# Attention layer, opening stage: order of the first weight split, the rotation tables, the identity and one transfer

## Chip, cores and metric
One Trainium2 chip, eight cores, one program on all of them. The metric is the device time of the slowest core in microseconds. Engines: TensorE (PE), VectorE (DVE), ScalarE (ACT), GpSimd (POOL) and SyncE (SP), which only issues transfers here.

## What is computed
One transformer layer on x of 4 x 512 x 256 (float32). Attention with 16 query heads of 128, four key/value heads from a latent of 64, RMS norm and rotation of queries and keys, a top-64 choice of keys from head 0, a soft cap, a distance bias, a gate per head; then layer norm, a feed-forward with ternary weights and a second layer norm.

```python
q = (x @ w_q + b_q).reshape(b, t, HEADS, HEAD_DIM)
kv = (x @ w_down + b_down) @ w_up + b_up
q = _rmsnorm(q, qn_w); k = _rmsnorm(k, kn_w)
q = _apply_rotary(q, emb); k = _apply_rotary(k, emb)
idx = jax.lax.top_k(s, SEL_TOPK)[1]          # s: head 0, first 64 dims, causal
scores = jnp.tanh(scores / SOFTCAP) * SOFTCAP + alibi + amask
y = jnp.einsum('bhqk,bhkd->bhqd', softmax(scores), v)
y = y * sigmoid(y @ gate_w + gate_b)
x = _layernorm(x + y @ w_o + b_o)
x = _layernorm(x + ffn(x))
```

## The kernel before
Each core takes one batch and every second row of it: 256 query rows, all 512 keys. Everything is unrolled, and each engine runs one list of steps in an order written out by hand; a step waits on semaphores, and whatever stands behind it on its engine waits too.

The projections are cut into 13 units: unit 0 is query head 0 (two row blocks), unit 1 the keys of group 0, units 2 and 3 query heads 1 to 3 for one row block each, then for each further group one key unit and two query units. A unit goes this way. TensorE projects it (`project(i)`). ScalarE sums the squares of each block (`measure(i)`, signal `squared`) and, from unit 2, copies it out of PSUM (`copy_unit(i)`). GpSimd makes 1/rms (`mean_square(i)`, `root(i)`, line 1201, four columns for a key unit, three for units 2 and 3). VectorE or GpSimd multiply by the rotation tables (`rotated_sin` twice, line 435; `rotated_cos` once, line 422), add (`rotated_sum`, line 446) and scale (`unit_scaled`, line 454). TensorE turns it (`turn(i)`, line 591), ScalarE stores it (`store_unit(i)`, line 792). VectorE does units 0 and 1 up to their terms and the sum and scale of unit 1; GpSimd does the sum and scale of unit 0, then units 2 to 6, beginning with `rotated_sin(2, 0)`.

The key units need w_up in two parts, since each weight is split into a high and a low half. For the first 128 columns VectorE makes the high half (`up_high`, line 959) and the low half (`up_low`, line 964, into `w_up_lo_bias`); for the other 896 ScalarE makes the high half (its own `up_high`, line 873) and VectorE the low half (`up_low_rest`, line 969). `project(1)` on TensorE waits for the latents (`latent_low` on VectorE, line 953, and `latB_done` from ScalarE), for the bias rows of w_up (`bup_in`) and for `up_high` and `up_low`. `project(4)` and the values wait for `up_low_rest`. `project(0)` waits for the bias rows of the queries (`brow_in`). `project(2)` and `project(3)` wait for query weight piece 1 (`wq_in[1]`), `project(3)` also for the terms of unit 0.

The rotation tables (`rope_tables`) are eight products (`table_rows`, line 947) of the raw cosines and sines (`trig_in`, which lies in the tile `softcapped`) and the norm weights, which TensorE has spread over the partitions (`spread_norms`, after the sign steps `signs(1)` and `signs(3)`). `bf16_identity` (line 974) copies the identity out of `constants` as bf16; it is read by TensorE when it turns the selection masks, long after.

The top-64 choice (`store_selection`, line 983, then `taken`) runs on VectorE after the selection scores, which need `store_unit(0)` and `store_unit(1)`.

On the SP queue the order is: x for the keys with w_down (two transfers), the first 128 columns of w_up, query piece 0 with the query rows of x; then three waits (VectorE's bias parts, two memsets), four bias rows (4 KB to `w_up_lo_bias` and 8 KB to `h_hi_lo`, twice), the rotation input (384 KB); then query piece 1 (384 KB), constants (192 KB), the other columns of w_up (448 KB), query pieces 2 to 4 (512 KB each), and later inputs.

Of the kernel before, what the change touches and what calls it, by code (L numbers as in the profile page):

```python
# [126 lines left out]
def layer_program(nc, x_down, x_wq, rows, w_up, w_o, gate_w, w1, w2, small, norm_w, table, dist, trig, out):  # L127
    with ExitStack() as ctx:
# [82 lines left out]
        trig_in = th_flat[:, 0:(NT + NQT) * HD].rearrange("p (c n h) -> p c n h", c=2, n=NT + NQT)  # L211
# [213 lines left out]
        def rotated_sin(eng, ops, i, c):  # L425

            n = unit_width(i)
            if i < DIRECT:
                eng.wait_ge(squared, i + 1)
            else:  # L430
                eng.wait_ge(copied, i - DIRECT + 1)
            if i >= 2:
                eng.wait_ge(added[i - 2], 1)
            eng.wait_ge(key_tables if UNITS[i][0] == "K" else row_tables, 4)
            ops.tensor_tensor(half_blocks(blocks(rot[:, i % 2, 1, 0:HD * n]), c), half_blocks(blocks(unit_source(i)), 1 - c),  # L435
                              half_blocks(unit_table(i, 1), c), ALU.mult).then_inc(terms_done[i], 1)
# [26 lines left out]
        @block.sync  # L463
        def _(sp):
            for k in range(KD):
                at = slice(k * (T + P), (k + 1) * (T + P))
                sp.dma_start(xkd[:, at], x_down[:, at]).then_inc(xk_in[k], 16)
            sp.dma_start(wup[:, 0:HD], w_up[:, 0:HD]).then_inc(wup_in[0], 16)
            for i in range(5):
                at = slice(KD * TQ + WQ_AT[i] if i else 0, KD * TQ + WQ_AT[i + 1])  # L470
                sp.dma_start(xwq[:, at], x_wq[:, at]).then_inc(wq_in[i], 16)
                if i == 0:
                    sp.wait_ge(bias_split, 1)
                    sp.wait_ge(setup_pool, 3)
                    sp.wait_ge(setup_dve, 2)
                    for part in range(2):
                        sp.dma_start(wB[LATENT + part:LATENT + part + 1, :].bitcast(F32), bhl[:, part, BC:].bitcast(F32)).then_inc(bup_in, 16)
                        sp.dma_start(brow_q[part:part + 1, :].bitcast(F32), bhl[:, part, 0:NQ // P].bitcast(F32)).then_inc(brow_in, 16)
                    sp.dma_start(trig_in.rearrange("p c n h -> p (c n h)"), trig).then_inc(trig_loaded, 16)
                if i == 1:  # L480
                    sp.dma_start(con[:, 0:C_OFFDIAG], table[:, 0:C_OFFDIAG]).then_inc(con_in, 16)
                    sp.dma_start(wup[:, HD:], w_up[:, HD:]).then_inc(wup_in[1], 16)
            for part in range(2):
                sp.dma_start(brow[part:part + 1, :].bitcast(F32), bhl[:, part, NQ // P:BC].bitcast(F32)).then_inc(layer_bias_in, 16)
            sp.dma_start(con[:, C_OFFDIAG:C_END], table[:, C_OFFDIAG:C_END]).then_inc(offdiag_in, 16)
            sp.dma_start(D[:], dist).then_inc(D_in, 16)
            sp.dma_start(gw[:], gate_w).then_inc(gw_in, 16)
            sp.wait_ge(nw_spread, 1)
            sp.dma_start(wo[:], w_o).then_inc(wo_in, 16)
            sp.dma_start(res[:], rows).then_inc(res_in, 16)  # L490

            sp.wait_ge(projected, NU)
            sp.dma_start(wraw[:, 0, :], w1).then_inc(w1_in, 16)
            sp.dma_start(wraw[:, 1, :], w2).then_inc(w2_in, 16)
            for j in range(NQT):
                sp.wait_ge(y_done[j], 1)
                sp.dma_start(out[P * j:P * (j + 1), :], y[:, j, :]).then_inc(y_out, 16)
            sp.wait_ge(y_out, 16 * NQT)
# [419 lines left out]
        def _(dve):  # L918
# [5 lines left out]
            def bias_parts(part):  # L924
                if part == 0:
                    dve.wait_ge(cols_in, 16)
                    nc.vector.tensor_copy(bhl[:, 0, :], braw).then_inc(bias_hi, 1)
                else:
                    dve.wait_ge(bias_hi, 1)
                    nc.vector.tensor_tensor(bhl[:, 1, :], braw, bhl[:, 0, :].bitcast(F32), ALU.subtract).then_inc(bias_split, 1)  # L930

            def signs(w):

                dve.wait_ge(norm_row_in, 16)
                first_ = nrow[:, HD * w:HD * (w + 1)].rearrange("p (a c i) -> p a c i", a=2, c=2)[:, :, 0, :]
                nc.vector.tensor_scalar(first_, first_, -1.0, None, ALU.mult).then_inc(nw_signed, 1)

            def table_rows(at, c):

                first_, n, w, done = {KEY_COS: (0, NT, 2, key_tables), KEY_SIN: (0, NT, 3, key_tables),  # L940
                                      ROW_COS: (NT, NQT, 0, row_tables), ROW_SIN: (NT, NQT, 1, row_tables)}[at]
                dve.wait_ge(nw_spread, 1)
                dve.wait_ge(trig_loaded, 16)
                pairs = trig_in[:, w % 2, first_:first_ + n, :].rearrange("p n (a i) -> p n a i", a=2)
                weights = nw[:, HD * w:HD * (w + 1)].rearrange("p (a c i) -> p a c i", a=2, c=2)
                table_ = rope[:, at:at + n, :].rearrange("p n (a c i) -> p n a c i", a=2, c=2)
                nc.vector.tensor_tensor(table_[:, :, :, c, :], pairs, weights[:, :, c, :].unsqueeze(1).broadcast_to([P, n, 2, HD // 4]),
                                        ALU.mult).then_inc(done, 1)

            def latent_low():  # L950

                dve.wait_ge(lat_hi, 2)
                nc.vector.scalar_tensor_tensor(latA[LATENT:P, :], v_ps[LATENT:P, :], bd[LATENT:P, :], latA[LATENT:P, :].bitcast(F32),
                                               ALU.add, ALU.subtract).then_inc(lat_lo, 1)

            def up_high():

                dve.wait_ge(wup_in[0], 16)
                nc.vector.tensor_copy(wA[:, 0:HD], wup[:, 0:HD]).then_inc(wup_hi, 1)

            def up_low():

                dve.wait_ge(wup_hi, 1)
                nc.vector.tensor_tensor(wB[0:LATENT, 0:HD], wup[0:LATENT, 0:HD], wA[0:LATENT, 0:HD].bitcast(F32), ALU.subtract).then_inc(wup_lo, 1)  # L964
# [6 lines left out]
            def bf16_identity():  # L971

                dve.wait_ge(con_in, 16)
                nc.vector.tensor_copy(identb[:], ident)
# [168 lines left out]
                nc.vector.tensor_tensor(hr[:, f % HSLOTS, 1, :], hf[:, f % HSLOTS, :], hr[:, f % HSLOTS, 0, :].bitcast(F32),  # L1143
                                        ALU.subtract).then_inc(hlo_done, 1)

            bias_parts(0); bias_parts(1); up_high(); signs(1); signs(3); latent_low(); table_rows(KEY_COS, 0)
            table_rows(KEY_COS, 1); table_rows(ROW_COS, 0); up_low(); bf16_identity(); table_rows(KEY_SIN, 0)
            table_rows(ROW_COS, 1); table_rows(ROW_SIN, 0); table_rows(ROW_SIN, 1); rotated_sin(dve, nc.vector, 0, 0)
            rotated_sin(dve, nc.vector, 0, 1); rotated_cos(dve, nc.vector, 0); table_rows(KEY_SIN, 1)
            rotated_sin(dve, nc.vector, 1, 0); rotated_sin(dve, nc.vector, 1, 1); rotated_cos(dve, nc.vector, 1)  # L1150
            up_low_rest(); rotated_sum(dve, nc.vector, 1); unit_scaled(dve, nc.vector, 1); store_selection(0, True)
            taken(0, 0); store_selection(1, False); taken(0, 1); store_selection(1, True); taken(0, 2); taken(1, 0)
            taken(1, 1); taken(0, 3); taken(1, 2); taken(1, 3); taken(0, 4); taken(1, 4); taken(0, 5); taken(1, 5)
            taken(0, 6); taken(1, 6); taken(0, 7); taken(1, 7); taken(0, 8); taken(1, 8); taken(0, 9); taken(0, 10)
            taken(1, 9); taken(1, 10); taken(0, 11); taken(1, 11); taken(0, 12); taken(0, 13); taken(1, 12); taken(0, 14)
            taken(1, 13); taken(1, 14); taken(0, 15); taken(1, 15); not_selected(0); not_selected(1); own_kept(0)
            own_kept(1); distances(0); distances(1); rotated_sin(dve, nc.vector, 8, 0); biased(0)
            rotated_sin(dve, nc.vector, 7, 0); rotated_cos(dve, nc.vector, 7); biased(1); rotated_sin(dve, nc.vector, 7, 1)
            unit_scaled(dve, nc.vector, 6); lower_part(4); lower_part(5); denominators(0); normalise(0)
            rotated_cos(dve, nc.vector, 9); lower_part(6); rotated_sin(dve, nc.vector, 8, 1); biased(2)  # L1160
            rotated_sin(dve, nc.vector, 9, 0); rotated_cos(dve, nc.vector, 8); biased(3); denominators(1); normalise(1)
            rotated_sin(dve, nc.vector, 9, 1); denominators(2); lower_part(7); normalise(2); gated(0)
            rotated_sin(dve, nc.vector, 10, 0); denominators(3); biased(4); rotated_cos(dve, nc.vector, 10); gated(1)
# [133 lines left out]
```

## Time and profile before

| | us |
|---|---|
| median of the runs | 131.56 (131.36 to 133.87, 3 runs) |
| the profiled execution | 131.48 |
| its span on the slowest core (core 5) | 129.3 |
| its span on the fastest core (core 2) | 125.9 |
| PE busy | 117.2 (91%) |
| DVE busy | 92.5 (72%) |
| ACT busy | 75.8 (59%) |
| POOL busy | 65.7 (51%) |

A span runs from the first to the last instruction of a core, so the execution has 2.2 us more around it. In a timeline each row gives the start, the duration, the engine, the line, what is written and read, the count, and in brackets how long the engine stood idle before and what ended that. A row with a count above 1 merges neighbours, and its duration is that of all. Where no core is named, the row is of core 5.

### The profile page before, as it was taken

Reading aid. Unit: us, or ns where it says so; the run is one execution under the profiler, and the core shown is the slowest. Engines: PE = TensorE matmul, PEld = TensorE weight load, DVE = VectorE, ACT = ScalarE, POOL = GpSimd, SP = SyncE. Lnnn points to the kernel's source line nnn. Section 1 sums busy time; section 2 is a strip of 40 time slices with the busy share of each in tenths; the row PEclk is TensorE's granted clock in tenths of the full one; section 3 lists DMA queues with packets and bytes.
Section 4 is the critical chain, followed back from the end, with each engine's and each line's share of the span. In section 5 each row is a group of like instructions: output and inputs, shape, how many; then the busy total and the mean of one; then the engine's idle time right before and its main releaser. Section 6 shows DMA issues by size and latency. Waiting matters only on the chain.

```text
span 129.3 us, 2300 instructions; the slowest of 8 cores (125.9 to 129.3 us)
## 1 busy us (share of the span) xinstructions
PE 117.2 (91%) x713; PEld 98.5 (76%) x713; DVE 92.5 (72%) x236; ACT 75.8 (59%) x226; POOL 65.7 (51%) x74
## 2 busy tenths in 40 slices
PE   6993499799999987999999999999999999999950
PEld 6643467637777565899999999999999989789940
DVE  5220597099999999897977797677926756559872
ACT  4041065787995758769768979658285262516500
POOL 8302049999999994999956347044000040620011
PEclk9999658999999999999999999999999999999999
DMA  3929999998100000980000000000000000000002
GB/s 90 251 31 189 310 311 304 344 324 302 46 3 0 0 0 0 317 332 5 3 0 5 0 3 0 0 5 0 0 0 0 5 0 0 0 0 0 5 0 81
DMA packets 3901, 10.55 MB, mean 82 GB/s; under 512 B 1329, under 2 KB 1969, under 8 KB 3378
## 3 DMA queue, kind: packets, MB, share of 16 engines
q1 hardware_dynamic: 3744, 10.39, 25.9%
q8 instruction: 6, 0.10, 0.3%
q14 instruction: 5, 0.04, 0.1%
q10 hardware_dynamic: 146, 0.03, 0.1%
HBM read 10.12 MB, written 0.26 MB: 80 GB/s over the span
## 4 chain that ended last, share of the span: by engine, by line
PE 53%; POOL 11%; DVE 6%; issue 2%; POOLq 1%; ACT 0%; DVEq 0%
PE psum L503 47%; PE psum L591 3%; POOL rotated L446 3%; POOL rotation_terms L435 3%; PE psum L676 3%; POOL rotation_terms L422 2%; POOL rstd L1201 2%; DVE bn_stats L1102 1%; POOL ln_rstd L1219 1%; DVE softcapped L1031 1%; PE psum L705 1%; DVE rotation_terms L435 1%; DVE qT_hi_lo L1036 0%; DVE rotated L454 0%; DVE rotation_terms L422 0%
## 5 line engine op out<-in xcount | busy, mean ns | idle before, releaser
L503 PE MATMUL psum<-V_and_twos,probs 128*128 128x129 f32 x192 | 24.0, 275 | 0.0
L503 PEld LDWEIGHTS psum<-V_and_twos,probs 128*128 128x128 f32 x192 | 23.4, 192 | 0.7 <-issue 0.2
L446 POOL TENSOR_TENSOR rotated<-rotation_terms 128x512 f32<-128x512 f32 (+2 forms) x12 | 15.7, 1306 | 13.1 <-DVE rotation_terms L435 6.9
L1214 POOL TENSOR_SCALAR rope_tables<-x_queries_T_and_w_q,w_half_scale 128x512 f32<-128x512 f32 x4 | 6.7, 1673 | 25.5 <-DVE w_half_scale L1050 14.1
L770 ACT ACTIVATE squares<-psum 128x128 bf16<-128x128 f32 x48 | 12.9, 303 | 10.5 <-PE psum L503 10.5
L503 PE MATMUL psum<-x_queries_T_and_w_q 128*128 128x512 f32 (+2 forms) x40 | 17.5, 566 | 0.0
L503 PE MATMUL psum<-w_o,y_gated 128*128 128x256 f32 x64 | 16.4, 381 | 0.1
L1201 POOL TENSOR_TENSOR rstd<-mean_squares,minus_half 128x4 f32<-128x4 f32 (+2 forms) x13 | 15.7, 1209 | 0.6
L1031 DVE SCALAR_TENSOR_TENSOR softcapped<-distance,softcapped 128x640 f32<-128x640 f32 x16 | 14.3, 892 | 0.6 <-ACT softcapped L815 0.6
L824 ACT ACTIVATE probs<-softcapped 128x640 f32<-128x640 f32 x16 | 11.8, 738 | 2.5 <-DVE softcapped L1031 2.4
L503 PEld LDWEIGHTS psum<-w_o,y_gated 128*128 128x128 f32 x64 | 11.5, 190 | 1.8 <-DVE y_gated L1093 0.5
L503 PE MATMUL psum<-qT_hi_lo,kT_hi_lo 128*128 128x512 f32 (+3 forms) x72 | 12.8, 326 | 0.0
L503 PEld LDWEIGHTS psum<-qT_hi_lo,kT_hi_lo 128*128 128x128 f32 x72 | 11.2, 188 | 0.9
L503 PEld LDWEIGHTS psum<-x_queries_T_and_w_q 128*128 128x128 f32 x40 | 7.7, 216 | 5.4 <-issue 5.3
L832 ACT ACTIVATE y_T<-psum 128x256 f32<-128x256 f32 x16 | 6.2, 385 | 8.4 <-PE psum L676 8.3
L770 ACT ACTIVATION_READ_ACCUMULATOR squares<-psum 128x1 f32 x48 | 10.8, 234 | 0.0
L503 PEld LDWEIGHTS psum<-ones_square 128*128 128x128 f32 x56 | 8.3, 231 | 2.0 <-DVE ones_square L919 1.0
L503 PE MATMUL psum<-ones_square 128*128 128x128 f32 x56 | 8.8, 321 | 1.0 <-DVE ones_square L919 1.0
L503 PE MATMUL psum<-y_T,gate_w 128*128 128x256 f32 x32 | 9.7, 384 | 0.0
L503 PE MATMUL psum<-w_up_hi_hi,latent_T_hi_lo 128*128 128x128 f32 (+1 forms) x20 | 6.2, 335 | 3.6 <-DVE w_up_lo_bias L964 3.6
L591 PE MATMUL psum<-constants,rotated 128*128 128x128 f32 x48 | 7.6, 277 | 1.6 <-DVE qT_hi_lo L1036 1.0
L998 DVE MATCH_REPLACE8 sel_work<-top,sel_work 128x256 f32<-128x256 f32 (+1 forms) x16 | 8.6, 542 | 0.0
(117 smaller groups left out, 247.3 us busy)
## 6 DMA issues: line engine op xcount, KB each, us to landing
w_o<-in_w_o SPq DMA_DIRECT2D x1, 2048.0 KB, 18.2
x_queries_T_and_w_q<-in_w SPq DMA_DIRECT2D x2, 1024.0 KB, 7.7
x_queries_T_and_w_q<-in_x_wq SPq DMA_DIRECT2D x3, 512.0 KB, 10.5
gate_w<-in_gate_w SPq DMA_DIRECT2D x1, 1024.0 KB, 13.8
x_queries_T_and_w_q<-in_x_wq SPq DMA_DIRECT2D x2, 384.0 KB, 5.6
x_keys_T_and_w_down<-in_x_down SPq DMA_DIRECT2D x2, 320.0 KB, 4.2
w_up_twice<-in_w_up SPq DMA_DIRECT2D x1, 448.0 KB, 8.0
softcapped<-in_trig SPq DMA_DIRECT2D x1, 384.0 KB, 5.3
```

The source lines that it names most:

```text
L435: ops.tensor_tensor(half_blocks(blocks(rot[:, i % 2, 1, 0:HD * n]), c), half_blocks(blocks(unit_source(i)), 1 - c), half_blocks(unit_table ...
L446: ops.tensor_tensor(s, rot[:, i % 2, 0, 0:HD * n], rot[:, i % 2, 1, 0:HD * n], ALU.add).then_inc(added[i], 1)
L503: return pe.matmul(o, lhsT, rhs, start=start, stop=stop, skip_group_check=True)
L591: m = pe.transpose(o, qn[:, i % 2, HD * n:HD * (n + 1)], ident)
L676: m = pe.transpose(yT_ps[:, P * j:P * (j + 1)], yq[:, s % 2, j, :], ident)
L770: m = nc.scalar.activation(sq[:, i % 2, HD * n:HD * (n + 1)], unit_psum(i)[:, HD * n:HD * (n + 1)], ACT.Square, accum_out=ssq[:, i, n:n + 1])
L824: nc.scalar.activation(live(pr[:, s % 2, :]), halves(capped_head(s)), ACT.Exp, scale=SOFTCAP).then_inc(probs_done, 1)
L832: nc.scalar.activation(yn[:, s % 2, :], yT_ps, ACT.Copy).then_inc(yn_done, 1)
L998: nc.vector.match_replace(v, top8[:, j, :], v, TAKEN).then_inc(topk_link[j], 1)
L1031: nc.vector.scalar_tensor_tensor(v, D[:].rearrange("p (k c) -> p k c", c=STEP), -slope(s) / SOFTCAP, v, ALU.mult, ALU.add).then_inc(biased ...
L1201: nc.gpsimd.tensor_tensor(rstd[:, i, 0:n], msq[:, i, 0:n], mhalf[:, 0:n], ALU.pow).then_inc(rstd_done, 1)
L1214: nc.gpsimd.tensor_scalar(below[:, 0, :], wraw[:, i, o], wscale[:, 2 + i:3 + i], None, ALU.is_lt).then_inc(compared, 1)
```

## The change
VectorE's list: the two sign steps go ahead of `up_high`; `up_low` follows `up_high` at once, ahead of `latent_low` and of all table steps, where it stood behind three of them; `bf16_identity` goes from between table steps to behind `unit_scaled(1)`. SP's list: the rotation input is issued in front of the three waits and the four bias rows. No step is added, removed or altered.

```diff
                 sp.dma_start(xwq[:, at], x_wq[:, at]).then_inc(wq_in[i], 16)
                 if i == 0:
+                    sp.dma_start(trig_in.rearrange("p c n h -> p (c n h)"), trig).then_inc(trig_loaded, 16)
                     sp.wait_ge(bias_split, 1)
                     sp.wait_ge(setup_pool, 3)
                     sp.wait_ge(setup_dve, 2)
                     for part in range(2):
                         sp.dma_start(wB[LATENT + part:LATENT + part + 1, :].bitcast(F32), bhl[:, part, BC:].bitcast(F32)).then_inc(bup_in, 16)
                         sp.dma_start(brow_q[part:part + 1, :].bitcast(F32), bhl[:, part, 0:NQ // P].bitcast(F32)).then_inc(brow_in, 16)
-                    sp.dma_start(trig_in.rearrange("p c n h -> p (c n h)"), trig).then_inc(trig_loaded, 16)
...
-            bias_parts(0); bias_parts(1); up_high(); signs(1); signs(3); latent_low(); table_rows(KEY_COS, 0)
-            table_rows(KEY_COS, 1); table_rows(ROW_COS, 0); up_low(); bf16_identity(); table_rows(KEY_SIN, 0)
-            table_rows(ROW_COS, 1); table_rows(ROW_SIN, 0); table_rows(ROW_SIN, 1); rotated_sin(dve, nc.vector, 0, 0)
+            bias_parts(0); bias_parts(1); signs(1); signs(3); up_high(); up_low(); latent_low(); table_rows(KEY_COS, 0)
+            table_rows(KEY_COS, 1); table_rows(ROW_COS, 0); table_rows(KEY_SIN, 0); table_rows(ROW_COS, 1)
+            table_rows(ROW_SIN, 0); table_rows(ROW_SIN, 1); rotated_sin(dve, nc.vector, 0, 0)
...
-            up_low_rest(); rotated_sum(dve, nc.vector, 1); unit_scaled(dve, nc.vector, 1); store_selection(0, True)
+            up_low_rest(); rotated_sum(dve, nc.vector, 1); unit_scaled(dve, nc.vector, 1); bf16_identity()
```

## Rows read from the trace of the kernel before
**Rows 1.** The page, 40 slices of the span: granted clock, and DMA in tenths.
```profile
PEclk9999658999999999999999999999999999999999
DMA  3929999998100000980000000000000000000002
```
**Rows 2.** Timeline of VectorE, core 5: start us, us, engine, line, operation, idle before.
```profile
8.61 0.76 DVE L953 SCALAR_TENSOR_TENSOR latent_T_hi_lo<-psum,bias_columns,latent_T_hi_lo 64x512 fp32r<-64x512 f32 x1 [2.44 <-ACT latent_T_hi_lo L865]
13.32 0.95 DVE L947 TENSOR_TENSOR rope_tables<-softcapped,psum 128x256 f32<-128x256 f32 x3 [3.96 <-DMA softcapped<-in_trig]
...
15.59 0.23 DVE L974 CAST ident_bf<-constants 128x128 bf16<-128x128 f32 x1 [1.13 <-DMA constants<-in_table]
...
19.37 1.07 DVE L969 TENSOR_TENSOR w_up_lo_bias<-w_up_twice,w_up_hi_hi 64x896 fp32r<-64x896 f32 x1
...
25.83 0.42 DVE L983 TENSOR_TENSOR sel_work<-psum,constants 128x256 f32<-128x256 f32 x1 [3.69 <-PE psum L503]
```
**Rows 3.** Timeline of TensorE, core 5, the first matmul of unit 1.
```profile
14.61 0.45 PE L503 MATMUL psum<-w_up_hi_hi,latent_T_hi_lo 128*128 128x128 f32 x1 [3.62 <-DVE w_up_lo_bias L964]
```
**Rows 4.** Timeline of GpSimd, core 5.
```profile
12.10 0.70 POOL L1201 TENSOR_TENSOR rstd<-mean_squares,minus_half 128x2 f32<-128x2 f32 x1
17.75 0.73 POOL L446 TENSOR_TENSOR rotated<-rotation_terms 128x256 f32<-128x256 f32 x1 [4.95 <-DVE rotation_terms L422]
...
19.41 1.93 POOL L1201 TENSOR_TENSOR rstd<-mean_squares,minus_half 128x4 f32<-128x4 f32 x1
21.41 0.20 POOL L1195 TENSOR_SCALAR mean_squares<-sum_squares 128x3 f32<-128x3 f32 x1
...
24.04 1.13 POOL L435 TENSOR_TENSOR rotation_terms<-unrotated,rope_tables 128x192 f32<-128x192 f32 x2
...
26.48 1.01 POOL L1201 TENSOR_TENSOR rstd<-mean_squares,minus_half 128x4 f32<-128x4 f32 x1
```
**Rows 5.** The page's head: spans of slowest and fastest core.
```profile
span 129.3 us, 2300 instructions; the slowest of 8 cores (125.9 to 129.3 us)
```
**Rows 6.** Timelines of core 2: VectorE, TensorE, ScalarE and GpSimd.
```profile
10.73 0.95 DVE L947 TENSOR_TENSOR rope_tables<-softcapped,psum 128x256 f32<-128x256 f32 x3 [1.46 <-DMA softcapped<-in_trig]
...
12.02 0.30 PE L503 MATMUL psum<-w_up_hi_hi,latent_T_hi_lo 128*128 128x128 f32 x1 [1.12 <-DVE w_up_lo_bias L964]
...
15.28 0.95 ACT L873 ACTIVATE w_up_hi_hi<-w_up_twice 128x896 fp32r<-128x896 f32 x1 [0.99 <-DMA w_up_twice<-in_w_up]
...
21.27 1.13 POOL L435 TENSOR_TENSOR rotation_terms<-unrotated,rope_tables 128x192 f32<-128x192 f32 x2
```
**Rows 7.** Chain of work, start us, us, what: core 2, then core 5.
```profile
48.57 0.63 PE psum L591 x4
...
51.99 0.63 PE psum L591 x4
```
**Rows 8.** Timeline of SP's queue, core 5: start and time of issue.
```profile
2.09 0.43 SPq L471 DMA_DIRECT2D x_queries_T_and_w_q<-in_x_wq  x1
...
7.25 0.59 SPq L478 DMA_DIRECT2D h_hi_lo<-biases_hi_lo  x1
7.88 0.58 SPq L479 DMA_DIRECT2D softcapped<-in_trig  x1
...
9.44 0.43 SPq L482 DMA_DIRECT2D w_up_twice<-in_w_up  x1
```
**Rows 9.** DMA issues, core 5: KB each, median us from issue to landing.
```profile
w_up_twice<-in_w_up SPq DMA_DIRECT2D x1, 448.0 KB, 8.0
...
h_hi_lo<-biases_hi_lo SPq DMA_DIRECT2D x2, 8.0 KB, 2.2
```
**Rows 10.** Timeline of ScalarE, core 5: the rest of w_up, then unit 2's squares.
```profile
17.60 0.97 ACT L873 ACTIVATE w_up_hi_hi<-w_up_twice 128x896 fp32r<-128x896 f32 x1
19.57 0.28 ACT L770 ACTIVATE squares<-psum 128x128 bf16<-128x128 f32 x1 [1.00 <-PE psum L503]
...
20.25 0.21 ACT L770 ACTIVATION_READ_ACCUMULATOR squares<-psum 128x1 f32 x1
```

More of the change, by code:

```diff
@@ L1152, in _ @@
[L1152 to L1160, printed above, removed]
+            up_low_rest(); rotated_sum(dve, nc.vector, 1); unit_scaled(dve, nc.vector, 1); bf16_identity()
@@ new lines, in _ @@
+            store_selection(0, True); taken(0, 0); store_selection(1, False); taken(0, 1); store_selection(1, True)
+            taken(0, 2); taken(1, 0); taken(1, 1); taken(0, 3); taken(1, 2); taken(1, 3); taken(0, 4); taken(1, 4)
+            taken(0, 5); taken(1, 5); taken(0, 6); taken(1, 6); taken(0, 7); taken(1, 7); taken(0, 8); taken(1, 8)
+            taken(0, 9); taken(0, 10); taken(1, 9); taken(1, 10); taken(0, 11); taken(1, 11); taken(0, 12); taken(0, 13)
+            taken(1, 12); taken(0, 14); taken(1, 13); taken(1, 14); taken(0, 15); taken(1, 15); not_selected(0)
@@ L1161, in _ @@
+            not_selected(1); own_kept(0); own_kept(1); distances(0); distances(1); rotated_sin(dve, nc.vector, 8, 0)
+            biased(0); rotated_sin(dve, nc.vector, 7, 0); rotated_cos(dve, nc.vector, 7); biased(1)
+            rotated_sin(dve, nc.vector, 7, 1); unit_scaled(dve, nc.vector, 6); lower_part(4); lower_part(5); denominators(0)
+            normalise(0); rotated_cos(dve, nc.vector, 9); lower_part(6); rotated_sin(dve, nc.vector, 8, 1); biased(2)
             rotated_sin(dve, nc.vector, 9, 0); rotated_cos(dve, nc.vector, 8); biased(3); denominators(1); normalise(1)
```

## The prediction
> **What bounds the kernel now.** I read the profile in four passes: the slices, the opening of the slowest core engine by engine, the same opening on the fastest core, and the chain of work on both. The slices [rows 1] show TensorE's clock at half speed in the fifth and sixth slice (12.9 to 19.4 us) and a DMA hole in the third slice (6.5 to 9.7), just before the transfers the opening waits for.
>
> The opening of core 5 [rows 2, 3] has one cause for its stalls. VectorE finishes `latent_low` at 9.37 and then stands 3.96 us for the rotation tables' input. `up_low`, whose inputs have long been there, is queued behind three table steps, so the lower half of the first up weights is ready only at 14.5, and TensorE, idle for 3.62 us, begins `project(1)` at 14.61. Then VectorE waits another 1.13 us for the constants, for an identity that nothing needs before the masks are turned, some 20 us later. GpSimd waits 4.95 us for the first rotation terms and starts at 17.75 [rows 4]; from there its work lies end to end and reaches `rotated_sin(2, 0)`, the first step of unit 2, at 24.04.
>
> Does this opening set the end? The eight cores answer, as their tables arrive at different times. Fastest and slowest are cores 2 and 5 [rows 5]; their table steps start at 10.73 and 13.32 [rows 2, 6]. The turn of unit 7 (TensorE line 591, four matmuls, after which TensorE is full) starts at 48.57 and 51.99 [rows 7]. From there to the end it is 125.9 - 48.57 = 77.3 and 129.3 - 51.99 = 77.3 us. The six others, read in the same way, have spans of 126.9 to 128.4 and the same 77.3 to 77.6 us. So whatever is gained up to that turn comes out at the end in full. Before it two engines run side by side. GpSimd needs 27.3 us from `rotated_sin(2, 0)` to the turn on core 2 (21.27 to 48.57) and 27.95 on core 5, whose difference is one slow operation. VectorE's top-64 starts at 25.83 on core 5 and has 26.2 us to the turn [rows 2, 7]; it is taken whole below, though it may have slack.
>
> **The change, part by part.**
>
> *SP.* The tables' DMA (0.58 us of issue) goes in front of three waits. SP issued the first query piece by 2.52 and stood idle until VectorE's bias parts came at 5.4 [rows 8], so the issue costs nothing, and the bias rows leave when they do today. Everything behind them leaves one issue slot earlier, 7.88 - 7.25 = 0.63 us [rows 8]. The transfer (384 KB) moves into the hole. The price of 384 KB in a full stream: w_up's rest, 448 KB, lands at 9.44 + 8.0 = 17.44 [rows 8, 9], the constants in front of it at 15.59 (VectorE's wait ends [rows 2]), so 448 KB take 1.85 us and 384 KB 1.6 us. The hole begins near 7.1, so the tables land at about 8.7. Bounds: from the hole's start in the slice, 8.1; with the slow start of today's burst (9.7 to 13.3, 3.6 us) 10.7. Needed: 9.37. Stall 0, at most 1.3 us.
>
> *VectorE.* Both sign steps go ahead of `up_high`, `up_low` ahead of `latent_low`. All of it lies in the 2.44 us in which VectorE waited for ScalarE [rows 2]; should the norm row be late, `up_high` has cover until 10.99. The identity (0.23 us) goes into the 3.69 us before the top-64 [rows 2]: nothing. Its 1.13 us wait disappears.
>
> *Step 1.* `project(1)` then needs only what exists at 10.99, when TensorE ends `project(0)` (14.61 less 3.62): bias rows landed (7.25 + 2.2 = 9.5 [rows 8, 9]), latents 9.37. It starts at about 11.0, 3.6 us earlier, and ends at 12.0, not slowed: on core 2, whose wait was 1.12 us, the first matmul takes 0.30 us, not 0.45 [rows 6, 3].
>
> *Step 2.* `project(2)` waits for query piece 1. It has the size of the tables and inherits their place: issued 7.88, landing 13.3 on core 5 (10.7 on core 2 [rows 6]). So a new wait of about 1.3 us stands on TensorE, from 12.0 to 13.3; today `project(2)` follows `project(1)` at once and starts over 16 us. Two projections at full clock end near 16.6.
>
> *Step 3.* GpSimd. Its first scale is ready at 12.8 [rows 4]; from 9.37 three table steps take 0.95 us, and the other four with unit 0's terms took 17.75 - 15.82 = 1.9 us behind the identity, which makes 12.3. So `rotated_sum(0)` starts at 12.8 for 17.75. End to end to unit 2 it is 24.04 - 17.75 = 6.3 us, giving 19.1 if nothing else is late.
>
> *Step 4: what is late next.* ScalarE's `up_high` waits for w_up's rest, and `measure(2)`, `measure(3)` and `store_unit(0)` are queued behind it. Today ScalarE starts it at 17.60, hardly later than the data [rows 10]. With 384 KB gone from in front, the data lands 1.6 us earlier, at 15.85 (bounds: 0.6 for the issue alone, 2.2 for both). `up_high` 15.85 to 16.8, three squares (19.57 to 20.45 today, 0.88 us [rows 10]) end at 17.6, `mean_square(2)` starts at 17.7 for 21.41, and the 2.63 us from there to unit 2 [rows 4] give 20.3. This is later than 19.1, so it decides.
>
> *A doubt on the roots.* Four columns took 1.93 us at 19.41 and 1.01 at 26.48 [rows 4]; the slow one lies over `up_low_rest` (19.37, 1.07 us) on VectorE [rows 2]. Afterwards that step falls near 16.8, away from the first root and close to the second. I add 0.2 of a possible 0 to 0.9 us: unit 2 at 20.5, gain 24.04 - 20.5 = 3.5 us. The Trainium skill (SBUF — State Buffer, Who interferes with whom) says that a VectorE instruction with two SBUF inputs and a GpSimd one that reads SBUF block each other for a whole instruction. The trace agrees (1.93 against 1.01); by that rule alone the 0.9 us would come back on the second root, and the gain would be 2.9 and not 3.5.
>
> *Step 5.* VectorE: `up_low_rest` near 16.8 to 17.8, `rotated_sum(1)` and `unit_scaled(1)` to 19.1, turn, copy and selection scores, top-64 near 21.4: 21.4 + 26.2 = 47.6. GpSimd: 20.5 + 27.3 = 47.8, which is later. I use core 2's 27.3 and not core 5's 27.95, whose extra is one root beside VectorE's distances, as top-64 would follow unit 2 by 0.9 us and not by core 5's 25.83 - 24.04 = 1.8; if it comes back, the end is 0.65 later. End: 47.8 + 77.4 = 125.2 us of span, for 129.3: 4.1 us less. The core with the latest w_up sets it; others gain 2 to 4 us.
>
> **Sum.** Span 125.2 plus the 131.48 - 129.3 = 2.2 us around it is 127.4; the profiled execution lies 0.08 under the median 131.56, so 127.5. All-low: rest of w_up 0.6 earlier still and no lengthened root, 126.4. All-high: 0.6 us instead of 1.6 on w_up and the full 0.9 on the root, less the 0.2 counted: 127.5 + 1.0 + 0.7 = 129.2.
>
> **Rivals.**
> *A, the stall moves whole to w_up's rest.* It lands at 17.4 as today, if all eight cores' bursts share a limit that a filled hole doesn't lift. For it: today's ScalarE has no slack there. Against: the hole is real and core 2, whose tables came 2.6 us sooner, had w_up's rest at 15.28 [rows 6], 2.2 sooner. Price: squares of unit 2 end 19.2, unit 2 at 21.9, span gain 2.1: 129.4.
> *B, nothing at the end.* The opening gain is absorbed before the turn. Against: 77.3 on both extreme cores. 131.5.
> *C, slower.* The bias rows now stand behind 384 KB of tables, and `project(0)` and `project(1)` both wait for them. It decides from a landing at 14.6 (9.5 today); at 17.5 it gives 131.5 + 2.9 = 134.4. The tables' latest landing of 10.7 and 2.2 us more is 12.9, below that. The Trainium skill (DMA: Bandwidth & Descriptors, Queues, rings and completion order) says that each DMA engine takes the descriptors of one ring in order, which is what would put the rows behind the tables; no row here shows such a pair.
>
> **How the numbers follow.** Forecast 0.78, A 0.12, B 0.06, C 0.04. A change of 2% (2.6 us, 128.9) is about what a measurement can tell from none. The forecast's own range 126.4 to 129.2 is over 128.9 in its last hundredths only. Faster 0.78, same 0.18 (A, B), slower 0.04. Range with eight in ten: 126.4 to 129.3.
>
> **What would show it.** Right: VectorE's table steps start within 0.5 us of `latent_low`'s end; `project(1)` at 11.0; TensorE waits about 1 us for `x_queries_T_and_w_q` before `project(2)`; its clock stays full; ScalarE waits for w_up before line 873, ending near 15.9 on the slowest cores; unit 2 on GpSimd near 20.5; 77.4 us from the turn of unit 7 to the end. Wrong: line 873 still at 17.4 (A), a wait for `h_hi_lo` or `w_up_lo_bias` over 3.6 us before 15 (C), or the turn of unit 7 at 52 after an early opening (B).

## The result and the profile after

The changed kernel takes 128.51 us (median of 4 runs, 127.64 to 130.84); the kernel before, measured beside it, 132.28 us (4 runs). The ratio is 0.974, 95% interval 0.9691 to 0.979. The profiled execution took 128.62 us, with a span of 126.4 us on core 7, the slowest, for 131.48 and 129.3 before: 2.9 us less, where I had forecast 4.1. Some executions of a kernel run in a second, slower state: medians here are over all runs and ratios over the undisturbed ones, so a ratio need not be that of its two medians.

The page of the changed kernel, head, clock and DMA slices, and its transfers, answer to [rows 1, 5, 9].
```profile
span 126.4 us, 2300 instructions; the slowest of 8 cores (123.6 to 126.4 us)
...
PEclk9999996579999999999999999999999999999999
DMA  3999999994000004930000000000000000000002
...
x_queries_T_and_w_q<-in_x_wq SPq DMA_DIRECT2D x2, 384.0 KB, 5.3
...
w_up_twice<-in_w_up SPq DMA_DIRECT2D x1, 448.0 KB, 5.4
softcapped<-in_trig SPq DMA_DIRECT2D x1, 384.0 KB, 7.6
```
The hole in the third slice is gone, and the first stretch of bulk ends about a slice earlier. But the clock, which was low in slices 5 and 6, is low in slices 7 to 9 instead, where it was nearly full before.

VectorE, the timeline of core 7, for [rows 2].
```profile
8.29 0.76 DVE L953 SCALAR_TENSOR_TENSOR latent_T_hi_lo<-psum,bias_columns,latent_T_hi_lo 64x512 fp32r<-64x512 f32 x1 [1.34 <-ACT latent_T_hi_lo L865]
10.27 1.87 DVE L947 TENSOR_TENSOR rope_tables<-softcapped,psum 128x256 f32<-128x256 f32 x7 [1.22 <-DMA softcapped<-in_trig]
...
15.15 1.07 DVE L969 TENSOR_TENSOR w_up_lo_bias<-w_up_twice,w_up_hi_hi 64x896 fp32r<-64x896 f32 x1
...
21.28 0.42 DVE L983 TENSOR_TENSOR sel_work<-psum,constants 128x256 f32<-128x256 f32 x1 [3.21 <-PE psum L503]
...
23.72 0.42 DVE L983 TENSOR_TENSOR sel_work<-psum,constants 128x256 f32<-128x256 f32 x1
```
TensorE, same core, for [rows 3].
```profile
10.89 0.33 PE L503 MATMUL psum<-h_hi_lo,ones_r 128*128 128x128 f32 x1 [0.84 <-DMA h_hi_lo<-biases_hi_lo]
...
11.62 0.28 PE L503 MATMUL psum<-w_up_hi_hi,latent_T_hi_lo 128*128 128x128 f32 x1
...
20.10 2.85 PE L503 MATMUL psum<-kT,qT 64*128 64x256 f32 x4 [1.45 <-ACT kT L792]
```
GpSimd and ScalarE, same core, for [rows 4, 10].
```profile
13.56 0.73 POOL L446 TENSOR_TENSOR rotated<-rotation_terms 128x256 f32<-128x256 f32 x1
...
15.23 1.89 POOL L1201 TENSOR_TENSOR rstd<-mean_squares,minus_half 128x4 f32<-128x4 f32 x1
...
19.82 1.13 POOL L435 TENSOR_TENSOR rotation_terms<-unrotated,rope_tables 128x192 f32<-128x192 f32 x2
...
13.72 0.97 ACT L873 ACTIVATE w_up_hi_hi<-w_up_twice 128x896 fp32r<-128x896 f32 x1
```
And the turn of unit 7 in its chain of work, for [rows 7].
```profile
49.07 0.63 PE psum L591 x4
```
Three rows of other cores for comparison: the selection scores of core 0, the rest of w_up on core 1, and the start of unit 2 there.
```profile
20.30 1.55 PE L503 MATMUL psum<-kT,qT 64*128 64x256 f32 x4 [1.45 <-ACT kT L792]
...
16.08 0.95 ACT L873 ACTIVATE w_up_hi_hi<-w_up_twice 128x896 fp32r<-128x896 f32 x1 [3.03 <-DMA w_up_twice<-in_w_up]
...
20.64 1.13 POOL L435 TENSOR_TENSOR rotation_terms<-unrotated,rope_tables 128x192 f32<-128x192 f32 x2
```
The opening runs as meant: `project(1)` starts at 11.62 for 14.61, seven table steps lie together, GpSimd starts at 13.56 for 17.75 and unit 2 at 19.82 for 24.04. That is 4.2 us gained. At the turn of unit 7 it is 51.99 - 49.07 = 2.9. So 1.3 us are lost between 20 and 49, and the row that shows where is the selection scores' at 20.10: four passes in 2.85 us, which take 1.55 on core 4. They follow a wait of 1.45 us for the stored keys, and the granted clock of the core reads 0.60 from 20 to 21 and 0.50 from 21 to 27. Core 2 has the same picture. Cores 1 and 3 are at half clock earlier, between 13 and 17, where `project(2)` takes 2.93 and 2.92 us; cores 0, 4, 5 and 6 stay at full clock.

| trace of the change | c0 | c1 | c2 | c3 | c4 | c5 | c6 | c7 |
|---|---|---|---|---|---|---|---|---|
| unit 2 starts on GpSimd | 20.03 | 20.64 | 19.79 | 20.43 | 18.85 | 19.18 | 19.66 | 19.82 |
| turn of unit 7 | 47.34 | 47.91 | 49.04 | 47.78 | 46.18 | 46.49 | 47.01 | 49.07 |
| difference | 27.3 | 27.3 | 29.2 | 27.4 | 27.3 | 27.3 | 27.4 | 29.2 |
| span | 124.8 | 125.2 | 126.3 | 125.1 | 123.6 | 123.9 | 124.4 | 126.4 |

From that turn to the end it is 77.3 to 77.5 us on all eight, as before. Without the 1.95 us on cores 2 and 7 the slowest of this execution would be core 1 with 125.2, which is the forecast span.

### The profile page after: what moved, and what is told of

Same layout as the page of the kernel before. It is cut to its first block, busy times and chain, and to the rows that moved or that the text cites. A ratio compares the mean times of both kernels' runs of the same rounds, so it can differ in the third digit from the quotient of the medians.

```text
span 126.4 us, 2300 instructions; the slowest of 8 cores (123.6 to 126.4 us)
## 1 busy us (share of the span) xinstructions
PE 117.0 (93%) x713; PEld 97.8 (77%) x713; DVE 92.7 (73%) x236; ACT 75.5 (60%) x226; POOL 64.9 (51%) x74
## 4 chain that ended last, share of the span: by engine, by line
PE 73%; DVE 7%; DMA 6%; POOL 5%; issue 3%; ACT 2%; SPq 1%; POOLq 0%; DVEq 0%
PE psum L503 66%; PE psum L591 3%; DMA h_hi_lo<-biases_hi_lo 3%; POOL rstd L1201 3%; PE psum L676 3%; DMA bias_columns<-in_small 3%; DVE bn_stats L1102 1%; DVE distance L1022 1%; SPq L478 1%; POOL ln_rstd L1219 1%; PE psum L705 1%; DVE rotation_terms L435 1%; DVE softcapped L1031 1%; ACT unrotated L783 1%; ACT squares L770 1%
## 5 line engine op out<-in xcount | busy, mean ns | idle before, releaser
L1214 POOL TENSOR_SCALAR rope_tables<-x_queries_T_and_w_q,w_half_scale 128x512 f32<-128x512 f32 x4 | 6.7, 1674 | 25.4 <-DVE w_half_scale L1050 14.1
L1201 POOL TENSOR_TENSOR rstd<-mean_squares,minus_half 128x4 f32<-128x4 f32 (+2 forms) x13 | 14.7, 1136 | 0.6
L503 PEld LDWEIGHTS psum<-w_o,y_gated 128*128 128x128 f32 x64 | 11.5, 190 | 1.8 <-DVE y_gated L1093 0.5
L503 PE MATMUL psum<-qT_hi_lo,kT_hi_lo 128*128 128x512 f32 (+3 forms) x72 | 12.8, 326 | 0.0
L824 ACT ACTIVATE probs<-softcapped 128x640 f32<-128x640 f32 x16 | 11.8, 738 | 1.6 <-DVE softcapped L1031 1.5
L770 ACT ACTIVATION_READ_ACCUMULATOR squares<-psum 128x1 f32 x48 | 11.1, 243 | 0.0
L1195 POOL TENSOR_SCALAR mean_squares<-sum_squares 128x4 f32<-128x4 f32 (+2 forms) x13 | 3.8, 291 | 11.2 <-ACT squares L770 10.3
L996 DVE MAX8 top<-sel_work 128x8 f32<-128x256 f32 (+1 forms) x16 | 8.4, 551 | 0.1
```

The costliest lines, as they stand in the source:

```text
L503: return pe.matmul(o, lhsT, rhs, start=start, stop=stop, skip_group_check=True)
L770: m = nc.scalar.activation(sq[:, i % 2, HD * n:HD * (n + 1)], unit_psum(i)[:, HD * n:HD * (n + 1)], ACT.Square, accum_out=ssq[:, i, n:n + 1])
L824: nc.scalar.activation(live(pr[:, s % 2, :]), halves(capped_head(s)), ACT.Exp, scale=SOFTCAP).then_inc(probs_done, 1)
L996: nc.vector.max(top8[:, j, :], v).then_inc(topk_link[j], 1)
L1195: nc.gpsimd.tensor_scalar(msq[:, i, 0:n], ssq[:, i, 0:n], 1.0 / HD, RMS_EPS, ALU.mult, ALU.add).then_inc(msq_done, 1)
L1201: nc.gpsimd.tensor_tensor(rstd[:, i, 0:n], msq[:, i, 0:n], mhalf[:, 0:n], ALU.pow).then_inc(rstd_done, 1)
```

## The experiments

All ratios are against the kernel before, run beside each on its chip.

**The transfer alone.**
```diff
+                    sp.dma_start(trig_in..., trig).then_inc(trig_loaded, 16)   # ahead of the three waits
-                    sp.dma_start(trig_in..., trig).then_inc(trig_loaded, 16)   # behind the bias rows
```


> The transfer alone, VectorE's list as before. My theory: the tables' input is there by about 10, so up_low, behind three table steps, is ready at 11.2 and costs at most 0.3 us, because the bias rows land only near 10.8. But the identity, queued in front of five table steps, waits for the constants, which land near 13: unit 0's terms end near 15.2 and not 13.1. So about 1.8 us of the gain are lost: ratio 0.985 to 0.99, against 0.974 for the whole change. Rival, the transfer is the whole gain: ratio 0.974. Rival, the orders are the gain: 1.00.

Measured: 131.69 us, ratio 0.9997 (0.9945 to 1.005). No gain at all: the forecast range is missed, and the figure of the second rival (1.00) is met.

**VectorE's order alone**, the transfer behind the bias rows as before.
```diff
-                    sp.dma_start(trig_in..., trig).then_inc(trig_loaded, 16)   # ahead of the three waits
+                    sp.dma_start(trig_in..., trig).then_inc(trig_loaded, 16)   # behind the bias rows
```


> VectorE's order alone, the tables' transfer where it was. My theory: project(1) starts at 11, but unit 0's terms wait for the tables until 13.3 and end near 16 on the slow cores, for 17.7 before; unit 2 starts on GpSimd 1.2 to 1.6 us earlier: ratio 0.988 to 0.992. TensorE waits longer for query piece 1 (12.0 to about 14.8) and its granted clock falls to half there. Rival, the transfer is the whole gain: ratio 1.00. Rival, the orders are the gain: 0.974.

Measured: 130.14 us, ratio 0.9906 (0.9876 to 0.9936), as expected. Unit 2 starts at 22.81 on the slowest core of its trace for 24.04 before, and TensorE waits 1.22 to 3.64 us for query piece 1; its clock then falls to half on four of the eight cores (0, 2, 3 and 7), and not on all. Apart the two parts give 0.0 and 0.9%, together 2.6: neither is worth much without the other.

**The identity back in front of the fourth table step**, all else as changed.
```diff
-            ... table_rows(ROW_COS, 0); table_rows(KEY_SIN, 0); ...
+            ... table_rows(ROW_COS, 0); bf16_identity(); table_rows(KEY_SIN, 0); ...
-            ... unit_scaled(dve, nc.vector, 1); bf16_identity()
+            ... unit_scaled(dve, nc.vector, 1)
```


> The whole change, but the identity goes back in front of the fourth table step. My theory: VectorE waits there for the constants until about 13, 2 us that delay every later step of the opening on GpSimd by up to 1.8: ratio 0.985 to 0.99, like the transfer alone. Rival, the identity costs only its own 0.2 us since ScalarE's wait for the rest of w_up decides: 0.974.

Measured: 131.54 us, ratio 0.9992 (0.9954 to 1.003). One step of 0.23 us takes the whole gain away. VectorE on core 0 of its trace:
```profile
9.38 0.95 DVE L947 TENSOR_TENSOR rope_tables<-softcapped,psum 128x256 f32<-128x256 f32 x3 [0.73 <-DMA softcapped<-in_trig]
14.83 0.23 DVE L974 CAST ident_bf<-constants 128x128 bf16<-128x128 f32 x1 [4.50 <-DMA constants<-in_table]
```
The tables' input is there at 9.3, but behind three steps VectorE stands until the constants land, which are queued behind query piece 1. I had put that landing at 13; it is 11.5 to 14.8 by core, unit 2 starts at 19.95 to 23.28, and the last cores decide: spans of 127.9 (core 0) and 128.3 (core 6, at half clock from 22 to 28). This explains the transfer alone too, whose trace has the same wait (0.5 to 3.9 us) and three cores with long half clock after it.

**`up_low` back behind three table steps**, all else as changed.
```diff
-            ... up_high(); up_low(); latent_low(); table_rows(KEY_COS, 0)
+            ... up_high(); latent_low(); table_rows(KEY_COS, 0)
-            table_rows(KEY_COS, 1); table_rows(ROW_COS, 0); table_rows(KEY_SIN, 0); ...
+            table_rows(KEY_COS, 1); table_rows(ROW_COS, 0); up_low(); table_rows(KEY_SIN, 0); ...
```


> The whole change, but up_low goes back behind three table steps. My theory: with the tables' input there at 10, up_low ends near 11.2, when the bias rows have just let TensorE finish project(0) (11.1 to 11.8): ratio as the whole change, 0.974, project(1) at most 0.2 us later. Rival, the early split of the first up weights is the main part of the gain: ratio 0.985 or more.

Measured: 128.75 us, ratio 0.9813 (0.9748 to 0.9878), its interval over that of the change. `project(1)` starts at 10.8 to 11.8 on seven cores, like in the change; on core 2 the tables came at 11.18 and it started at 13.13. VectorE and TensorE of that core:
```profile
12.05 0.28 DVE L964 TENSOR_TENSOR w_up_lo_bias<-w_up_twice,w_up_hi_hi 64x128 fp32r<-64x128 f32 x1
...
11.80 0.47 PE L503 MATMUL psum<-h_hi_lo,ones_r 128*128 128x128 f32 x1 [1.11 <-DMA h_hi_lo<-biases_hi_lo]
...
13.13 0.41 PE L503 MATMUL psum<-w_up_hi_hi,latent_T_hi_lo 128*128 128x128 f32 x1
```
Even there it isn't `up_low` that is late: it ended at 12.33, while TensorE, which had waited 1.11 us for the bias rows and was at half clock, was busy with `project(0)` until 13.13. On the seven others `up_low` ended 0.2 to 0.7 us before `project(1)` started. So with the tables' transfer early, the early split gains nothing on any core of this trace. At the median its worth isn't measured: the ratios differ by 0.005 to 0.007, less than either interval is wide, and the interval here also holds the rival's 0.985. It is the trace that speaks against that rival.

**The change once more**, as a reference for the next three.

> The changed kernel as it is, to be compared with the three below on one chip. Ratio 0.970 to 0.978. On a core whose TensorE clock stays full from 20 to 28 the turn of unit 7 comes 27.3 us after unit 2 starts on GpSimd; on one whose clock falls behind the wait for the stored keys, 29.2.

Measured: 128.87 us, ratio 0.9762 (0.9702 to 0.9823). No core of its trace is at half clock from 9 to 30, though cores 5 and 7 waited 1.31 and 1.45 us before the selection scores. Cores 4 to 7 have 27.3 us from unit 2 to the turn; cores 0 to 3, which read a granted clock of 0.81 from 28 to 38, have 27.9 to 28.4. So the 29.2 of the expectation met no test here.

**Ten unread matmuls behind `turn(1)`.**
```diff
-            ... turn(1); selection_scores(0); ...
+            ... turn(1); fill(10); selection_scores(0); ...      # ones x ones into an unused bank
```


> The whole change, plus ten matmuls of 128 columns that nobody reads on TensorE behind turn(1), so that it isn't idle for 1.45 us before the selection scores. Theory: the half clock after that wait costs cores 2 and 7 of the profiled run 1.95 us and makes them the slowest; without it every core's turn of unit 7 comes 27.3 us after unit 2, and the slowest core is the one with the latest rest of w_up: ratio 0.963 to 0.968, half clock on no core between 20 and 28. Rival, the half clock there is covered by VectorE's top-64 and GpSimd: same as the change, 0.974.

Measured: 130.63 us, ratio 0.98 (0.9725 to 0.9876). No half clock from 20 to 28, but no gain. On core 3 the selection scores ran at 22.43 and the top-64 began at 23.16, which is 2.6 us after unit 2 (20.58) for 1.0 to 1.9 in the change: the filler itself pushed them. On cores 4, 6 and 7, whose clock stayed full, this was paid in full: their turn of unit 7 comes 25.4 us after the top-64 starts and 28.0 us after unit 2, for 27.3 in the change. The interval excludes the theory's 0.963 to 0.968 and holds the rival's 0.974. In this execution cores 0 to 3 also read a granted clock of 0.81 from 28 to 38, so its spans are no measure.

**The bias rows on ScalarE's queue**, and so SP without its three waits.
```diff
-                    sp.wait_ge(bias_split, 1) ... four sp.dma_start(...)
+            act.wait_ge(bias_split, 1) ... four act.dma_start(...)
```


> The whole change, but the four bias rows are issued by ScalarE on its own queue, so that they don't stand behind the tables, and SP's stream runs on without its three waits. Theory: the rows' landing (4.3 us after issue with the tables in front, 2.2 before) and the pause of SP until 5 us each hold something; the rows land by 9.5, project(1) starts by 10.5, and the rest of w_up lands near 12.5 for 13.7 to 16.1. Then the tables alone hold unit 0's terms, and unit 2 starts near 19.2 for up to 20.6: ratio 0.960 to 0.968. Rival, the transfers are bound by the chip's rate and not by the order: unit 2 stays at 19.8 to 20.6, ratio 0.974.

Measured: 137.52 us, ratio 1.0384 (1.0319 to 1.0449), against both figures. Its transfers, and TensorE on the slowest core:
```profile
w_up_lo_bias<-biases_hi_lo ACTq DMA_DIRECT2D x2, 4.0 KB, 9.4
h_hi_lo<-biases_hi_lo ACTq DMA_DIRECT2D x2, 8.0 KB, 10.8
```
```profile
19.30 0.47 PE L499 MATMUL psum<-h_hi_lo,ones_r 128*128 128x128 f32 x1 [9.41 <-DMA h_hi_lo<-biases_hi_lo]
```
A queue of their own doesn't help rows of 8 KB against a bulk stream that no longer pauses: they need 10.8 us, where it was 4.3 in the change and 2.2 before [rows 9]. The rest of w_up gained nothing either: issued at 4.0 for 8.2 in the change, it landed at 4.0 + 10.4 = 14.4 us, for 13.6 on core 7 of the change and the 12.5 expected. The three waits of SP, which look like lost time, may be what lets the rows through. Two things were changed here at once, the queue and the pause; the run can't say what each costs.

**The rest of w_up ahead of the constants.**
```diff
+                    sp.dma_start(wup[:, HD:], w_up[:, HD:]).then_inc(wup_in[1], 16)
                     sp.dma_start(con[:, 0:C_OFFDIAG], table[:, 0:C_OFFDIAG]).then_inc(con_in, 16)
-                    sp.dma_start(wup[:, HD:], w_up[:, HD:]).then_inc(wup_in[1], 16)
```


> The whole change, but SP issues the rest of w_up ahead of the constants. Theory of the prediction, that the rest of w_up is what is late next: line 873 starts 0.6 to 0.8 us earlier on every core that waited for it, and unit 2 on those cores by as much: slowest such core 19.9 instead of 20.6, ratio 0.970. Rival, that wait is no longer the bound (on three of eight cores ScalarE waited less than 0.4 us): ratio as the change, 0.974.

Measured: 129.89 us for 132.44, a ratio of 0.981 of the medians; one of six runs took 143.11, and there is no interval. Line 873 starts at 13.3 to 15.3, for 13.7 to 16.1 in the change, as the theory said, and nothing came of it: unit 2 starts at up to 20.86, on core 2, whose `project(2)` ran at half clock, and the last to turn unit 7 are that core (49.64, of which some is a clock of 0.81 to 0.86 from 28 to 40) and core 1 (49.33), which was at half clock from 21 to 27.

**Unit 2's squares ahead of the wait for w_up.**
```diff
-            ... measure(1); up_high(); measure(2); measure(3); ...
+            ... measure(1); measure(2); up_high(); measure(3); ...
```


> The whole change, and on ScalarE measure(2) ahead of up_high, so that unit 2's squares don't stand behind the wait for the rest of w_up. It leaves every transfer as it is. Theory, from the prediction's step 4: in the changed kernel GpSimd waits up to 2.4 us for these squares. Without the wait it runs on from rotated_sum(0) (12.8 to 13.8) and unit 2 starts 5.4 to 5.9 us later, at 18.5 to 19.5 on every core for 18.9 to 20.6; up_low_rest comes later and no longer lies over root(1), which takes 1.03 us and not 1.9. Ratio 0.962 to 0.968. Rival, VectorE's top-64, which still needs the rest of w_up, binds at once: ratio 0.974, and the turn of unit 7 comes 25.4 us after the top-64 starts.

Measured: 129.0 us (128.02 to 142.88), ratio 0.982 (0.9756 to 0.9885): no better than the change. Half of the mechanism came as said: the `root(1)` takes 1.03 us on all eight cores, and TensorE's wait before the selection scores is 0.69 us on all eight, with no half clock behind it. But unit 2 starts at 19.9 to 22.15. On six cores the clock had fallen earlier, between 11 and 18. TensorE of core 0:
```profile
11.45 0.33 PE L503 MATMUL psum<-h_hi_lo,ones_r 128*128 128x128 f32 x1 [1.50 <-DMA h_hi_lo<-biases_hi_lo]
```
After that wait the clock reads half from 12 to 18, and `project(2)` takes 2.87 us for 1.50 at full clock. But the clock isn't all: on cores 2 and 5, where it stayed full, unit 2 starts at 19.96 and 20.77, which is 7.2 and 6.3 us after `rotated_sum(0)` and not 5.4 to 5.9. GpSimd of core 2:
```profile
18.42 0.32 POOL L1195 TENSOR_SCALAR mean_squares<-sum_squares 128x3 f32<-128x3 f32 x1 [1.35 <-ACT squares L770]
...
19.96 1.18 POOL L435 TENSOR_TENSOR rotation_terms<-unrotated,rope_tables 128x192 f32<-128x192 f32 x2
```
These are the squares of unit 3. GpSimd takes them before it begins unit 2, and `measure(3)` still stands behind `up_high` and its wait for w_up. The edit moved one of two such steps.

The record also settles the rival. VectorE and TensorE of core 2, the start of the top-64 and the turn of unit 7:
```profile
22.28 0.42 DVE L983 TENSOR_TENSOR sel_work<-psum,constants 128x256 f32<-128x256 f32 x1 [2.14 <-PE psum L503]
...
47.69 0.63 PE L591 MATMUL psum<-constants,rotated 128*128 128x128 f32 x4 [0.94 <-DVE qT_hi_lo L1036]
```
On cores 2, 3 and 5 the turn comes 25.4 us after the top-64 starts, as the rival says, and 27.7 us after unit 2. An earlier unit 2 would have changed nothing there: the top-64, which needs the rest of w_up, binds first.

**Five unread matmuls** instead of ten.
```diff
+            ... turn(1); fill(5); selection_scores(0); ...
```


> As the run with ten unread matmuls behind turn(1), but with five (0.6 us). Ten pushed the selection scores themselves back on the cores that had waited only 0.7 us (top-64 2.6 us after unit 2 for 1.1). Theory: five lie within every such wait, the 1.45 us wait becomes 0.8, after which no core's clock has fallen: no half clock from 20 to 28, ratio 0.970. Rival, the fall there is too rare to move the median: 0.976 as the change.

Measured: 128.03 us (127.76 to 129.12), ratio 0.9778 (0.9733 to 0.9823). TensorE's idle before the selection scores is at most 0.34 us, no core is at half clock from 20 to 28, and the profiled spans lie between 123.7 and 125.7. The last is core 3, the one core whose clock fell, from 13 to 17. The interval excludes the theory's 0.970; the ratio isn't told apart from the change's.

**Both**, the squares first and five matmuls.

> Squares of unit 2 first, and five unread matmuls behind turn(1). If the first removes the slow root(1) and with it the 1.45 us waits of TensorE, the matmuls have nothing left to do: ratio as the squares alone. If they are two causes, 0.004 below it.

Measured: 129.07 us, ratio 0.9806 (0.9739 to 0.9874), as the squares alone. On cores 4, 5 and 7 the turn again comes 25.4 us after the top-64 starts, and 28.1 us after unit 2. The ratio is what one cause for both would give, but the intervals would hide a difference of 0.004 as well.

**Matmuls at all three waits.**
```diff
-            ... keep_busy(4); project(0); project(1); project(2); ...
+            ... keep_busy(9); project(0); project(1); keep_busy(6); project(2); ...
-            ... turn(1); selection_scores(0); ...
+            ... turn(1); fill(5); selection_scores(0); ...
```


> The five unread matmuls behind turn(1), and more of them at the two waits that the change has put into TensorE's opening: five (0.55 us) ahead of project(0), whose bias rows come late, and six (0.65 us) ahead of project(2), which waits for query piece 1. Theory: the two waits together let the clock fall from 13 to 17 on up to half of the cores, there project(2) and project(3) take 2.9 us and not 1.5, and one such core is the slowest. With the clock held, no core is at half clock from 12 to 28, unit 2 starts by 20.6 everywhere: ratio 0.968 to 0.972. Rival: the rest of w_up, landing at up to 16.1, holds the slowest core anyway, and the matmuls only take the place of the wait: 0.975 to 0.978.

Measured: 128.19 us (127.52 to 128.91), ratio 0.9709 (0.9668 to 0.975). The granted clock is full on all eight cores throughout the opening. `project(1)` starts up to 0.9 us later, at 11.35 to 12.68. TensorE of core 2, the slowest:
```profile
14.50 1.46 PE L503 MATMUL psum<-x_queries_T_and_w_q 128*128 128x384 f32 x4
15.97 1.45 PE L503 MATMUL psum<-x_queries_T_and_w_q 128*128 128x384 f32 x4
```
Its rest of w_up came only at 17.6 in this execution, so unit 2 started at 22.16 and the core ended at 126.8, 77.3 us after the turn at 49.49. With the clock held, the wait for w_up is what is left on this core, as the rival has it; the ratio lies in the theory's range, but "unit 2 starts by 20.6 everywhere" missed. It is the lowest ratio of all, but its interval overlaps that of the change, so it isn't shown to be faster.

## Why the forecast held, and where it missed

The forecast of 127.5 us is 0.969 of the time it started from, at the low end of the interval of the measured ratio. Its range is slightly mis-added: 0.6 and 0.2 us off 127.5 make 126.7 and not 126.4 at the low end, and in the doubt on the roots unit 2 at 21.2 would be a gain of 2.8 us and not 2.9.

*The bound.* That the opening comes out at the end in full, held: from the turn of unit 7 it is 77.3 to 77.5 us in the traces of the change and 77.3 in the last experiment. Rival B (absorbed) falls.

*The tables' landing.* Forecast 8.7 and no stall, at most 1.3 us; measured a first table step at 9.44 to 10.44, with a stall of 0.29 to 1.54 us. On core 7 they landed at 2.56 + 7.6 = 10.2, near the upper bound. The rate was as priced: from 7.1 to 8.7 that core moved 233 GB/s, some 373 KB, about the size of the tables, and 261 GB/s from there to 10.2. So other transfers landed beside them, or the last part of the tables was late on its own; which of the two isn't shown. It cost little, as unit 0's squares were as late.

*Step 1, `project(1)` at 11.0.* It started at 10.81 to 11.82. The bias rows were to land at 9.5; they landed at 10.1 to 11.1 and TensorE stood up to 1.19 us in front of them, on six of eight cores. This is rival C's mechanism at a small price: the sum had taken the rows' landing from the trace of before, where nothing stood in front of them. The run with the rows on ScalarE's queue shows its large price. C was to decide from a landing at 14.6; at 19.2 its rule gives 131.5 + 4.6 = 136.1 us, and that run took 137.5, on a chip where the kernel before took 132.4 and not 131.5, and with half clock beside it.

*Step 2, a wait for query piece 1 of 1.3 us.* 1.48 us on core 1, 0.44 on core 6 and 0.32 on core 3; on the other five TensorE stood at most 0.3 us.

*Step 3, 12.8 and 19.1 where w_up isn't late.* Core 7 is such a core (line 873 without a wait): GpSimd starts at 13.56 and unit 2 at 19.82, the 6.3 us between them as forecast and both 0.7 to 0.8 late, as `project(0)` had waited for the bias rows.

*Step 4, unit 2 at 20.5 on the core with the latest w_up.* Measured 20.64 (core 1), where ScalarE starts line 873 at 16.08 after 3.03 us of waiting, forecast 15.85. So rival A (w_up as late as before) falls, and the sum of these steps was right to 0.2 us. This core was at half clock from 14 to 16, but `project(2)` was done before line 873 was, so unit 2 lost nothing by it. What I hadn't priced apart is the identity: I booked its 1.13 us wait as vanishing with the rest. With the tables early and the identity in its old place the wait would have grown to 4.5 us and taken everything.

*The roots.* `root(1)` takes 1.03 us on cores 1, 3, 4, 5 and 6, where `up_low_rest` came after it, and 1.89 to 1.96 on 0, 2 and 7, where it lay over it. On the former the second root took 1.17 us, as before the change (1.16), and not the longer time that I had allowed for: on core 1 `up_low_rest` had ended at 18.14, just before it (18.29). The Trainium skill's rule (SBUF — State Buffer, Who interferes with whom), that such a VectorE step with two SBUF inputs and a GpSimd one that reads SBUF block each other, agrees with this and with all eight cores of the run with the squares first (1.03). Which of the two starts first matters: with `up_low_rest` at 15.15 and the root at 15.23 (core 7) the root takes 1.89, but on core 2 of the run with `up_low` back, where the root starts at 17.16 and `up_low_rest` at 17.52, they take 1.03 and 1.07 us, as they do alone.

*Step 5, the failed one.* It said "the core with the latest w_up sets it", with the sign "its clock stays full". I took 27.3 us from unit 2 to the turn for every core. The other path, from the top-64, I had at 21.4 + 26.2 = 47.6. On core 1 it was 22.50 + 25.4 = 47.9, level with unit 2's 20.64 + 27.3: the start 1.1 us later than forecast, the way 0.8 us shorter, so that the two errors nearly cancel, which is luck. On that core and core 3 the top-64 is as much a bound as unit 2 is. On cores 2 and 7 it was 29.2, as the clock fell to half (0.50 is 1.2 GHz) after TensorE's wait of 1.45 us for the stored keys. In this trace that wait is 1.45 and not 0.69 on just the three cores with the slow `root(1)`: there the later roots come late for ScalarE's scaled copies ahead of `store_unit(1)` (it stood 1.49 us for them on core 7, 0.64 on core 4). Other traces have exceptions both ways: 1.31 us with a root of 1.03 (core 5 of the change once more), and 0.69 with one of 1.89 (core 5 of the run with `up_low` back). Before the change core 0 had this too, but the slowest cores, whose w_up was late, never did. So in the profiled execution the 1.2 us between the forecast and the measured span are this term. That it is the clock is read from the traces: in all of them but that with the rows on ScalarE's queue (half clock to as late as 27 after waits of 8.3 to 10.0 us) half clock between 21 and 30 stands only on cores whose wait for the keys was 1.3 to 1.5 us, never after 0.69, and core 1 of the run with w_up first again has 29.2 us where it falls. That it holds the median was not shown, and the record speaks against it. Removing it (five matmuls) left the ratio at 0.978. In two other executions of the change the slowest core had a mean clock of 0.997 and 0.992 (0.971 in the profiled one) and yet spans of 126.2 and 125.5. With filler in all three waits the slowest core of each of the six executions had a mean clock of 0.994 or more and a span of 125.4 to 126.8. So 125.2 as the span of the slowest core was too low without any half clock as well; the late w_up of core 2 in the last experiment shows one reason, and how much of the rest is that stays open.

## To carry to other kernels

When a transfer is made early, look for every step between its use and its old place that waits for another transfer: one unneeded wait in an in-order list can eat the whole gain, and moves that are worth 0.0 and 0.9% apart can be 2.6% together. Before moving a step ahead of a wait, list every step that its reader takes first: one left behind the wait can undo the move. Price small transfers by what will stand in front of them after the move, not by their landing in the old trace. Where the slowest of several cores is the metric, a cure for the core that is slowest today can uncover the next reason on another core, so forecast the maximum with the terms of all cores.

## What was not expected of the hardware

- Rows of 8 KB between SBUF places took 2.2 us from issue to landing in the pause of the stream, 4.3 us behind 384 KB, and 10.8 us on ScalarE's queue beside an unbroken stream on SP's; rows of 4 KB took 2.0, 4.7 and 9.4.
- The clock after a short idle differs between equal cores: after 1.45 us idle before the same matmul it stayed full on core 0 and fell on core 7 of one execution. In the opening it read half on none to six of eight cores from trace to trace of kernels that differ little there.
- With filler in all three waits no core was below full clock between 9 and 60 us, and the six runs lay within 1.1%.
